# Graph attention on one Trainium2 core: the order of units and projection quarters in a slot, three masks' engines, and the first group's sums

## The diff under test

In each slot the fourth unit follows the third at once, and the projection's third and fourth quarters come behind both. ScalarE starts a slot with the fourth exponential of the slot before, ahead of the high part, the copy of v and the first seed. In slots 3 of 8 the second unit's mask is a seed by ScalarE where it was a matrix product, the first unit's mask is written by VectorE at the end of the slot before, where it was a seed by ScalarE, the turning of h (four transposes) follows the second quarter and not the second unit, and VectorE takes the first maximum ahead of the low part. The last normalization of a batch moves from slot 0 to slot 2. For group 0 GpSimd adds one slot's exponentials and TensorE sums the other two itself (eight more products). The residual buffer y is doubled, so its load waits for the stores of a batch earlier.

```diff
--- before.py
+++ after.py
@@ -48,7 +48,9 @@
 
     SCALAR_SOON = (1, 4, 5, 6)
     SCALAR_FOURTH = (1, 5)
-    SCALAR_SECOND = (1, 4, 5, 6)
+    SCALAR_SECOND = (1, 3, 4, 5, 6)
+
+    VECTOR_FIRST = (3,)
     WARM_UP = 68
     KEEP_WARM = 10
     STEPS = 8
@@ -115,7 +117,7 @@
         inv_cols = sb("inv_cols", [P, N // HD])
         inv_sum = sb("inv_sum", [P, N // HD, HD])
         attnT = [[sb(f"attnT{i}{g}", [P, N]) for g in range(DT)] for i in range(2)]
-        y = sb("y", [P, TT, D])
+        y = [sb(f"y{i}", [P, TT, D]) for i in range(2)]
 
         def bank(name):
             return ctx.enter_context(nc.psum_tensor(name, [P, N], fp32))
@@ -163,6 +165,7 @@
         max_rows_ready = sem("max_rows_ready")
         max_stacked = [sem(f"max_stacked{g}") for g in range(DT)]
         seeded = sem("seeded")
+        seeded_first = sem("seeded_first")
         scores_done = sem("scores_done")
         probs_ready = sem("probs_ready")
         added = sem("added")
@@ -228,9 +231,12 @@
             return ((j == 1 and s % SLOTS not in SCALAR_SECOND) or (j == 3 and s % SLOTS not in SCALAR_FOURTH) or q < 2
                     or s >= SLOTS * B - MAX_AHEAD)
 
+        def by_vector(q):
+            return not by_matrix(q) and q % G == 0 and q // G % SLOTS in VECTOR_FIRST
+
         def seeds(q):
 
-            return sum(not by_matrix(i) for i in range(q + 1))
+            return sum(not by_matrix(i) and by_vector(i) == by_vector(q) for i in range(q + 1))
 
         def group_summed(s):
 
@@ -266,7 +272,7 @@
 
             if b < 3:
                 return [None, [-5, -5, -4, -4], [4] * TT][b]
-            return [SLOTS * (b - 3) + i for i in (6, 6, 7, 8)]
+            return [SLOTS * (b - 3) + i for i in (6, 6, 7, 10)]
 
         def tiles_at(s, slots):
 
@@ -288,9 +294,13 @@
 
             return (s + MAX_AHEAD) * G + max_order(s).index(j) + 1
 
+        def added_blocks(n):
+
+            return TT - 1 if 0 < n < GROUPS - 1 else 1
+
         def adds(n, k, j):
 
-            return (n * (TT - 1) + k - 1) * G + j + 1
+            return (sum(added_blocks(i) for i in range(n)) + k - 1) * G + j + 1
 
         block = ctx.enter_context(nc.Block())
 
@@ -343,13 +353,14 @@
                                  max_rows[g][:, part, :].bitcast(fp32)).then_inc(max_stacked[g], 16)
 
             def load_residual(b):
-                wait(sp, stored, 32 * b)
-                sp.dma_start(y[:, :, :], x_tiles[b]).then_inc(res_loaded, 16)
+
+                wait(sp, stored, 32 * (b - 1))
+                sp.dma_start(y[b % 2][:, :, :], x_tiles[b]).then_inc(res_loaded, 16)
 
             def store(b, n):
                 wait(sp, job_taken[f"o{n}"], b + 1)
                 tiles = slice(2 * n, 2 * n + 2)
-                sp.dma_start(out_tiles[b][:, tiles, :], y[:, tiles, :]).then_inc(stored, 16)
+                sp.dma_start(out_tiles[b][:, tiles, :], y[b % 2][:, tiles, :]).then_inc(stored, 16)
 
             load_x(2)
             stack_up(0)
...
@@ -434,7 +445,8 @@
             def residual(b):
                 wait(pool, res_loaded, 16 * (b + 1))
                 pool.wait_ge(c_ready, 1)
-                pool.tensor_tensor(y[:, :, :], y[:, :, :],
+                rows = y[b % 2]
+                pool.tensor_tensor(rows[:, :, :], rows[:, :, :],
                                    c_row[:, :].unsqueeze(1).to_broadcast([P, TT, D]), ALU.add).then_inc(res_ready, 1)
 
             pool.wait_ge(split_hi_ready, 3)
@@ -446,8 +458,7 @@
                     residual(b - 1)
                 if g == 1 and has(b + 3):
                     inverse_deviation(b + 3)
-
-                for k in range(1, TT if n < GROUPS - 1 else 2):
+                for k in range(1, added_blocks(n) + 1):
                     for j in range(G):
                         add(n, k, j)
                     if n == 0 and k == 1:
@@ -526,11 +537,15 @@
                 if n is None:
                     return
                 if n < GROUPS - 1:
-                    wait(pe, added, adds(n, TT - 1, G - 1))
+                    last = added_blocks(n)
+                    wait(pe, added, adds(n, last, G - 1))
+                    wait(pe, probs_ready, (n + 1) * TT * G)
                     guest(s, 3)
-                    for j in range(G):
-                        mm = pe.matmul(ps_max[3][j * HD:(j + 1) * HD, :], ones[:, :], sums[n % DT][:, j, :],
-                                       start=True, stop=True)
+                    for k in range(last, TT):
+                        for j in range(G):
+                            of = sums[n % DT] if k == last else probsT[k]
+                            mm = pe.matmul(ps_max[3][j * HD:(j + 1) * HD, :], ones[:, :], of[:, j, :],
+                                           start=(k == last), stop=(k == TT - 1))
                     mm.then_inc(sums_done, 1)
 
             def add_last(k):
@@ -568,7 +583,7 @@
                         pe.wait_ge(max_rows_ready, 1)
                     pe.matmul(dst[:, :], mask_diag[:, :], maskT[:, k, :], start=True, stop=False)
                 else:
-                    wait(pe, seeded, seeds(q))
+                    wait(pe, seeded_first if by_vector(q) else seeded, seeds(q))
 
                 pe.matmul(dst[:, :], stacks[g][:KROWS, 1, j, k * P:(k + 1) * P], stacks[g][:KROWS, 0, j, :],
                           start=False, stop=True, skip_group_check=not by_matrix(q)).then_inc(scores_done, 1)
@@ -687,12 +702,17 @@
                 unit(s, 0)
                 job(s, 0)
                 unit(s, 1)
-                turn_h(s)
+
+                late = s >= 0 and s % SLOTS == H_AT
+                if not late:
+                    turn_h(s)
                 job(s, 1)
                 turn_maxima(s)
+                if late:
+                    turn_h(s)
                 unit(s, 2)
+                unit(s, 3)
                 job(s, 2)
-                unit(s, 3)
                 job(s, 3)
                 if s == FIRST_SLOT:
                     keep_warm()
@@ -734,6 +754,15 @@
                 dve.tensor_tensor(rows[:, 1, :], turned_bank(n)[:TT * G, :P], rows[:, 0, :].bitcast(fp32),
                                   ALU.subtract).then_inc(max_rows_ready, 1)
 
+            def seed_first(s):
+
+                q = s * G
+                if not 0 <= q < GROUPS * TT * G or not by_vector(q):
+                    return
+                wait(dve, probs_ready, bank_user(q) + 1)
+                dve.tensor_scalar(bank_of(q)[:, :], maskT[:, q // G % TT, :].bitcast(fp32), MASK_SCALE, None,
+                                  ALU.mult).then_inc(seeded_first, 1)
+
             def low_part(s):
 
                 j, b = job_at(s - 1)
@@ -752,14 +781,15 @@
                 n = int(j[1])
                 wait(dve, job_done[j], b + 1)
                 wait(dve, res_ready, b + 1)
-                dve.tensor_tensor(y[:, 2 * n:2 * n + 2, :], ps_job[:, :].rearrange("p (t n) -> p t n", n=D),
-                                  y[:, 2 * n:2 * n + 2, :], ALU.add).then_inc(job_taken[j], 1)
+                rows = y[b % 2][:, 2 * n:2 * n + 2, :]
+                dve.tensor_tensor(rows, ps_job[:, :].rearrange("p (t n) -> p t n", n=D), rows, ALU.add).then_inc(job_taken[j], 1)
 
             def take_last(t):
                 dve.wait_ge(last_done[1], t + 1)
                 if t == 0:
                     dve.wait_ge(res_ready, B)
-                dve.tensor_tensor(y[:, t, :], last_bank[t][:, :D], y[:, t, :], ALU.add).then_inc(last_taken, 1)
+                rows = y[(B - 1) % 2][:, t, :]
+                dve.tensor_tensor(rows, last_bank[t][:, :D], rows, ALU.add).then_inc(last_taken, 1)
 
             def low_h(s):
                 for b, d in halves_h(s):
@@ -836,9 +866,14 @@
                     dve.tensor_tensor(c_row[:, :], ps_job[:, :D], bo_row[:, :], ALU.add).then_inc(c_ready, 1)
                 if s == -7:
                     dve.wait_ge(bias_ready, 1)
-                low_part(s)
                 n = group_summed(s)
-                maximum(s, 0)
+
+                if s >= SLOTS and s % SLOTS == H_AT:
+                    maximum(s, 0)
+                    low_part(s)
+                else:
+                    low_part(s)
+                    maximum(s, 0)
                 maximum(s, 1)
                 maximum(s, 2)
                 if n is None:
@@ -850,6 +885,7 @@
                     invert(n)
                     normalize(n)
                 low_h(s)
+                seed_first(s + 1)
                 layer_norm(s)
                 if s == -8:
                     dve.wait_ge(loaded["adj"], 16)
@@ -875,13 +911,15 @@
                 if j == 0:
                     wait(act, attn_done, (n - 1) * TT + k + 1)
                 if j == 0 and n > 0:
-                    wait(act, added, adds(n - 1, max(k, 1), G - 1))
+                    wait(act, added, adds(n - 1, min(max(k, 1), added_blocks(n - 1)), G - 1))
+                if j == 0 and n == 1 and k > 1:
+                    act.wait_ge(sums_done, 1)
```

(8 more changed lines are left out.)

## The computation

```python
h = jnp.maximum(_layernorm(x, axis=-1), 0.0)
q = (h @ Wq + bq).reshape(b, n, H, HD)
k = (h @ Wk + bk).reshape(b, n, H, HD)
v = (h @ Wv + bv).reshape(b, n, H, HD)
scores = jnp.einsum('bqhd,bkhd->bhqk', q, k) / jnp.sqrt(jnp.float32(HD))
scores = scores + (1.0 - adj)[None, None, :, :] * -1000000000.0
attn = jax.nn.softmax(scores, axis=-1)
out = jnp.einsum('bhqk,bkhd->bqhd', attn, v).reshape(b, n, d)
return x + out @ Wo + bo
```

## The kernel as it stood

| what | before |
|---|---|
| median of 3 runs | 672.34 us |
| the profiled execution's own time | 671.27 us |
| its span in the profile | 669.5 us |
| TensorE (PE) busy | 643.9 us, 96% |
| ScalarE (ACT) busy | 572.7 us, 86% |
| GpSimd (POOL) busy | 555.1 us, 83% |
| VectorE (DVE) busy | 523.2 us, 78% |
| granted TensorE clock | 0.997 |

### Profiler output for the unedited kernel

How to read it: one execution, slowest core, us unless ns; L and a number is a source line. 1 busy time by engine, 2 the same in 40 slices (tenths; PEclk the granted TensorE clock), 3 DMA queues, 4 the chain that set the end, 5 groups by cost and what they waited for, 6 DMA issues and landing times.

```text
span 669.5 us, 13160 instructions
## 1 busy us (share of the span) xinstructions
PE 643.9 (96%) x3799; PEld 373.0 (56%) x3799; DVE 523.2 (78%) x1448; ACT 572.7 (86%) x1080; POOL 555.1 (83%) x532
## 2 busy tenths in 40 slices
PE   8987999999999999999999999999999999999798
PEld 8653655555555555555555555656565555545354
DVE  4977878888797888878788887888888778778522
ACT  4468999999898999989999998989999898989652
POOL 5227998989988898998989899998989899687982
PEclk9999999999999999999999999999999999999999
DMA  7541643646534364552536464353545434244502
GB/s 228 126 96 54 157 106 98 158 112 163 123 90 117 92 163 112 152 131 88 131 91 158 111 171 116 92 129 84 158 112 143 112 104 96 75 127 111 143 18 79
DMA packets 61062, 79.12 MB, mean 118 GB/s; under 512 B 9152, under 2 KB 35904, under 8 KB 60992
## 3 DMA queue, kind: packets, MB, share of 16 engines
q1 hardware_dynamic: 60992, 78.29, 45.2%
HBM read 19.01 MB, written 8.39 MB: 41 GB/s over the span
## 4 chain that ended last, share of the span: by engine, by line
PE 81%; ACT 6%; issue 4%; DVE 3%; POOL 2%; DMA 2%; SPq 1%; ACTq 0%; POOLq 0%
PE ps_attn L519 17%; PE ps_prob L573 15%; PE ps_job L630 9%; PE ps_max L495 8%; PE ps_job L647 7%; PE ps_prob L569 6%; PE ps_job L640 6%; PE ps_max L573 4%; PE ps_max L532 4%; ACT probsT L879 3%; PE ps_max L602 2%; DVE masked_out L725 2%; DMA stacks<-parts 2%; POOL sums L432 2%; PE ps_job L461 1%
## 5 line engine op out<-in xcount | busy, mean ns | idle before, releaser
L725 DVE CUSTOM_DVE_ANT_0 masked_out<-ps_max,mask 128x512 f32<-128x512 f32 x512 | 323.5, 683 | 26.9 <-PE ps_max L495 26.8
L432 POOL TENSOR_TENSOR sums<-sums,probsT 128x512 f32<-128x512 f32 x248 | 310.3, 1295 | 0.5 <-ACT probsT L879 0.4
L879 ACT ACTIVATE probsT<-ps_prob 128x512 f32<-128x512 f32 x384 | 225.5, 592 | 35.3 <-PE ps_prob L573 29.2
L432 POOL TENSOR_TENSOR sums<-probsT 128x512 f32<-128x512 f32 x128 | 160.8, 1290 | 79.5 <-ACT probsT L879 79.5
L573 PE MATMUL ps_prob<-stacks 98*128 98x512 f32 x384 | 170.3, 444 | 3.6 <-ACT ps_prob L892 3.5
L519 PE MATMUL ps_attn<-probsT,v_sb 128*32 128x512 f32 x1024 | 136.5, 605 | 0.9 <-DVE attnT L792 0.9
L573 PEld LDWEIGHTS ps_prob<-stacks 98*128 98x128 f32 x384 | 72.1, 188 | 114.8 <-ACT ps_prob L892 77.3
L892 ACT ACTIVATE ps_prob<-maskT 128x512 f32<-128x512 f32 x213 | 127.7, 599 | 2.9
L879 ACT ACTIVATE probsT<-ps_max 128x512 f32<-128x512 f32 x128 | 76.4, 597 | 6.2 <-PE ps_max L573 0.9
L892 ACT ACTIVATE ps_max<-maskT 128x512 f32<-128x512 f32 x122 | 72.2, 592 | 7.8 <-DVE row_max L725 7.8
L495 PE MATMUL ps_max<-parts 32*128 32x512 f32 x512 | 68.6, 493 | 10.2 <-ACT probsT L879 7.3
(11 more groups left out here) (118 smaller groups left out, 917.5 us busy)
## 6 DMA issues: line engine op xcount, KB each, us to landing
stacks<-parts SPq DMA_DIRECT2D x384, 128.0 KB, 2.4
y<-in_x_dram SPq DMA_DIRECT2D x16, 512.0 KB, 4.0
out_dram<-y SPq DMA_DIRECT2D x32, 256.0 KB, 2.5
x_in<-in_x_dram SPq DMA_DIRECT2D x15, 512.0 KB, 3.9
adj_raw<-in_adj_dram SPq DMA_DIRECT2D x1, 1024.0 KB, 7.8
stacks<-max_rows SPq DMA_DIRECT2D x64, 8.0 KB, 1.8
x_in<-in_x_dram SPq DMA_DIRECT2D x4, 128.0 KB, 2.1
wq_raw<-in_L_gnn_Wq_dram SPq DMA_DIRECT2D x1, 256.0 KB, 3.8
```

Source lines behind the costliest of these rows:

```text
L432: pool.tensor_tensor(sums[g][:, j, :], first, probsT[k][:, j, :], ALU.add).then_inc(added, 1)
L725: dve.tensor_tensor_reduce(masked_out[i % 2][:, :], ps_max[j][:, :], mask[:, t, :], 1.0, -3e38, ALU.add, ALU.max, row_max[n % DT][:, j, t: ...
L879: act.activation(probsT[k][:, j, :], bank_of(q)[:, :], ACT.Exp).then_inc(probs_ready, 1)
```

## Measured

Slower: a run takes 1.4% more time than it did.

The changed kernel takes 681.63 us (median of 4 runs, 680.5 to 682.95), the kernel before 672.0 us (median of 4): a ratio of 1.0143, 95% interval 1.0119 to 1.0167. The forecast was 667.0 us, faster. The profiled execution took 682.95 us, its span is 681.1 us.

A forecast was written before the change was run, and what follows sets the result against it. TensorE was taken to bound the kernel, busy for 643.9 of 669.5 us. The terms summed as 672.3 - 3.5 - 1.5 - 1.3 + 1 = 667 us; predicted 667.0 us, range 661.5 to 672.5.

The forecast's parts named there:

- The step that failed: Start of a slot: with the left-over exponential in front, the first seed ends just in time, losing 1 us in all.
- The rival named in the prediction: High part and first seed 0.2 us late in most of 120 slots, half costing TensorE: 12 us, 678 us; slower given 0.11.
- The mask product in slot 3: Second unit's mask product, 0.23 us, leaves TensorE's stream in slots 3 of 8, in 15 of 16 batches: 3.5 us gained.
- the wait of the turning of h for a maximum: Same slot: h's transposes no longer wait for VectorE's unfinished maximum; 5.4 us in 12 cases, partly hidden, counted as 1.5 us.
- The sums of group 0: At the start: TensorE's 2.63 us wait for GpSimd goes, for eight more products: 0.6 us net, perhaps 1 more; 1.3 summed.
- What stays: The quad's wait for the third exponential, 6.5 us in 16 cases, remains because the order of its chain is not touched.
- The doubled residual buffer y: Doubling y was said to lie off the path, save at the very end; no time was counted for it.

## Afterwards

### Why the prediction was wrong

**What cost the time.** The forecast was 667.0 us and the changed kernel takes 681.63. The main cause is the exponential left over from the slot before, which ScalarE now takes in front of the high part and the first seed (the mask that it writes for a slot's first unit), in the two slots of eight that follow a normalization. There ScalarE works without a gap: third exponential, normalization, exponential, high part, seed. Before the change the seed ended 0.1 us ahead of the unit that needs it; one exponential more in front moves it by about 0.49 us, and TensorE stands 0.36 and 0.45 us ahead of the unit in two such slots of the trace. Over the run these slots, 7 and 0, take 11.6 us more. With the exponential put back behind the seed, and all else left changed, the kernel took 668.6 us in place of 681.63, and these slots 4.47 and 4.55 us in place of 4.85 and 4.97 in the mean. Put back in these two slots alone it took 667.88 us. The move alone, in the kernel before, gave 688.66 us, of which 12.4 us stand in these two slots. That the loss needs the normalization in front as well is shown twice: cutting the normalization to 8 columns freed 0.21 us of ScalarE and took 0.21 us off each slot, and in the last batches of the changed kernel, where none is left, the exponential leads and slots 7 and 0 are as long as before.

**What bounds the kernel.** The prediction said TensorE, with ScalarE mattering only where it holds TensorE. That held: ScalarE's busy time fell from 572.7 to 563.7 us while the kernel got slower, as only the order of its instructions across the boundary mattered.

**The step that failed.** The prediction said that with the exponential in front the first seed "will end just in time, and lose 1 us in all". It had read one boundary in the kernel before, where the seed ended at 368.46 and the unit's weights were loaded from 368.60, and took it for all eight. It is the boundary from a slot 2 to a slot 3, and a poor sample twice over. In slots 3 of the changed kernel VectorE writes the first unit's mask, so the exponential has no first seed there to make late. And ScalarE had a gap in it, 0.34 us ahead of the high part (timeline of the kernel before):

```profile
367.29 0.69 ACT L907 ACTIVATE parts<-ps_job,bk_col 128x512 fp32r<-128x512 f32 x1 [0.34 <-PE ps_job L630]
```

Behind a normalization there is no such gap. The two boundaries behind one cost 11.6 us, not 1. In the other six slots the estimate was, if anything, too high: with the exponential in front in these only, no slot was longer than with it behind the seed everywhere. The rival named in the prediction had the right mechanism, a late high part and seed and 678 us, but as 0.2 us in half of all slots; it is 0.44 and 0.48 us in two of eight.

**The mask product in slot 3, 3.5 us, and the wait of the turning of h for a maximum, 1.5 us.** Both went, and yet slot 3 became only 0.15 us shorter in each of 13 batches, 2.0 us in all and not 5.0. The product is worth 0.23 us there. In the kernel before the turning of h began 0.42 us after the unit in front of it (369.61 to 370.03), where products without a wait follow each other in 0.24 us, so that wait was worth some 0.18 us. What came back is a new wait. VectorE takes the first maximum ahead of the low part in this slot, and the output projection waits for the low part. Changed kernel, slot 3 (timeline):

```profile
375.65 0.69 DVE L745 CUSTOM_DVE_ANT_0 masked_out<-ps_max,mask 128x512 f32<-128x512 f32 x1 [0.28 <-PE ps_max L506]
376.27 0.75 DVE L773 SCALAR_TENSOR_TENSOR parts<-ps_job,bk_col,parts 128x512 fp32r<-128x512 f32 x1
376.52 0.50 PE L588 MATMUL ps_prob<-stacks 98*128 98x512 f32 x1
377.07 0.30 PEld L662 LDWEIGHTS ps_job<-wo_raw,attnT 128*128 128x128 f32 x2 [0.36 <-DVE parts L773]
377.07 0.70 PE L662 MATMUL ps_job<-wo_raw,attnT 128*128 128x256 f32 x2
```

The projection starts 0.55 us after the unit; in a slot 5 of this kernel, where nothing holds it, it is 0.34 us (347.74 to 348.08). The difference of 0.21 us takes back half of the 0.41 us saved, and leaves 0.20 us, against the 0.15 measured. That the maximum's place is to blame was read from this trace and not tried by itself.

**The sums of group 0, 1.3 us.** The changed kernel has GpSimd add up less of the first group and TensorE make eight more products. The prediction set the wait of 2.63 us against these products for 0.6 us, and perhaps 1 us more, and took 1.3 of the 1.6 into its sum without saying why. The size was about right: the slot in question took 8.12 us in place of 9.12, both at full clock, a gain of 1.0 us. With GpSimd given these additions back the changed kernel took 685.75 us, 4.1 us more on the medians, and this slot 12.14 us; but there the wait was 3.17 us, and TensorE ran at half of its clock from 68 to 72 us, right behind a stretch in which it had been busy for 4.69 of 8 us. Of the 4.0 us in that slot about 2.5 are the clock, which the kernel before did not lose at this place. The prediction looked neither at what the longer start does to the wait nor at the clock.

**What stays.** The wait of the quad (the four score products for row maxima) for the third exponential was said to stay, and slot 1, where it stands, took 5.43 us before and after. The wait itself fell from 6.5 to 4.1 us in 16 cases, without any gain: the time went into the fourth unit in front of it, as one slot 1 of the changed kernel shows (timeline):

```profile
369.04 0.39 PE L588 MATMUL ps_max<-stacks 98*128 98x512 f32 x1
369.35 0.51 PE L588 MATMUL ps_prob<-stacks 98*128 98x512 f32 x1
369.70 0.40 PE L645 MATMUL ps_job<-hT_lo,wq_hi 128*128 128x512 f32 x1
369.94 0.40 PE L645 MATMUL ps_job<-hT_hi,wq_lo 128*128 128x512 f32 x1
370.56 0.51 PE L506 MATMUL ps_max<-parts 32*128 32x512 f32 x4 [0.22 <-ACT probsT L917]
```

The fourth unit starts 0.31 us behind the third and the next product 0.35 us behind it, where products without a wait follow each other in 0.24 us (369.70 to 369.94): 0.18 us, about what the quad's wait fell from 0.42 to 0.22 us. In slot 5 the fourth unit asks for its seed sooner, and the slot is 0.1 us longer, 1.4 us in all; the move of that unit alone, in the kernel before, lengthened this slot by the same 0.1 us and the kernel to 673.73 us, a ratio of 1.0018 (0.9995 to 1.0041).

**A gain that no step named.** The doubled residual buffer y was said to lie off the path. The trace of the kernel before has two slots 2 of 5.30 and 5.46 us where the others take 4.54, 1.7 us in all; in both ScalarE's high part waited for a DMA transfer of parts, 1.15 and 1.31 us. The five traces with a doubled y have no slot 2 over 4.56 us from the second batch on. Of the two others with a single y, the one with the fourth unit moved alone has three such long slots and the one with the exponential moved alone has none. The doubled y was not tried by itself, so its part in this stays open.

**The balance.** Without the leading exponential the change is a gain, ratio 0.9938 (0.9917 to 0.9959), 3.7 us on the medians, against the 6.3 us that the prediction had summed for its gains.

### What to carry to other kernels

When an instruction is moved ahead of others on an engine that is busy for 86%, look at every kind of boundary it crosses, not at one: list what stands before it in each slot, and set the moved duration against the smallest slack. That an engine is idle on average says nothing; here it had 0.1 us to spare in just the two slots that followed a normalization. And look whether the boundary that you measure still exists after the change: the one read here loses its seed. Cutting the columns of a small instruction does not remove it: take the whole instruction away, or to another slot.

### What the runs showed of the hardware

An ACTIVATE with a bias and a scale of one value per partition took 382 ns at 8 columns and 608 ns at 256 in the run with cut normalizations, so most of a short one is fixed. The Trainium skill, ScalarE: Activation LUTs, section "What ACT_TABLE_LOAD costs", puts it at 186 ns plus 0.833 ns for each column and about 93 ns for each operand that is a pointer, with about 93 ns of overlap between neighbours. By that, an estimate for two pointers is 379 ns at 8 columns and 585 ns at 256, and the next instruction 0.29 us behind the short one; the trace agrees, with 382 ns and 0.28 us, and has 608 ns, or 0.59 us in the single rows, for the long one.

The granted clock can halve for some microseconds at the start of a run, and it does so in one run and not in another of nearly the same work. TensorE was busy for 2.22 and 2.23 of 4 us in the stretch from 44 to 48 us of two kernels that differ only in the order of slots 7 and 0; then the first, the changed kernel, ran at 0.57 of the clock and the second, with the exponential back in two slots, at full clock:

```profile
44.00:48.00 4.00, 2.22 (x14) 0.93 (x13) 1.89 (x7) 3.89 (x8) 3.19 (x3) 1.00 0.16 37
48.00:52.00 4.00, 4.00 (x17) 2.06 (x15) 2.65 (x9) 1.09 (x2) 1.78 (x2) 0.57 0.01 2
```

```profile
44.00:48.00 4.00, 2.23 (x15) 0.87 (x15) 1.89 (x6) 3.14 (x6) 3.98 (x4) 1.00 0.01 2
48.00:52.00 4.00, 4.00 (x25) 2.56 (x25) 3.29 (x13) 3.29 (x7) 1.01 (x1) 1.00 0.01 2
```

In the first the products ran at 1.2 GHz for a part of that stretch and at 2.4 GHz otherwise. The changed kernel's four runs fall in pairs with the mean clock of each: 682.95 and 682.64 us at 0.995, 680.62 and 680.5 us at 0.997 and 1.000. So of the 2.0 us that its profiled run had lost by slot 8, most is this, and not the change: slot 2 of the first batch, which lies in that stretch, took 6.11 us, against 4.54 us in the kernel before and 4.56 us in the two traces of changed kernels with the full clock there. The kernel with cut normalizations, one of these two, reached slot 8 at 79.53 us, ahead of the 80.05 us of the kernel before. The Trainium skill, TensorE: Matmul & The Clock Gate, section "What's actually happening", says that the throttled clock is the default and that activity releases it; the fall right behind a stretch with gaps agrees with that, and no run here shows why one run fell and the other did not.
